# Feed-forward pieces issued in pairs between the attention steps of a fused transformer layer

**Profiler page.** How to read it: one execution, slowest core, us unless ns; L and a number is a source line. 1 busy time by engine, 2 the same in 40 slices (tenths; PEclk the granted TensorE clock), 3 DMA queues, 4 the chain that set the end, 5 groups by cost and what they waited for, 6 DMA issues and landing times.

```text
span 1262.2 us, 22903 instructions
## 1 busy us (share of the span) xinstructions
PE 1161.6 (92%) x8396; PEld 854.2 (68%) x8396; DVE 863.8 (68%) x2239; ACT 760.2 (60%) x1550; POOL 504.5 (40%) x469
## 2 busy tenths in 40 slices
PE   5777889989998999999998999999999999999997
PEld 4667666767776776767776776767756666666666
DVE  8864967586867767596766767578686667676623
ACT  3567356656675655666665655556666555566772
POOL 4434443424343343534434244543434244433343
PEclk9789999999999999999999999999999999999999
DMA  6106001323312133411412033312422033302001
GB/s 152 43 25 194 7 27 59 94 76 112 99 52 68 34 110 124 112 58 52 127 59 69 35 96 118 92 49 68 123 72 85 10 119 104 98 10 60 27 26 50
DMA packets 70319, 94.48 MB, mean 75 GB/s; under 512 B 9920, under 2 KB 56384, under 8 KB 70208
## 3 DMA queue, kind: packets, MB, share of 16 engines
q1 hardware_dynamic: 62544, 86.53, 23.0%
q10 hardware_dynamic: 7664, 6.49, 1.7%
HBM read 48.57 MB, written 44.04 MB: 73 GB/s over the span
## 4 chain that ended last, share of the span: by engine, by line
PE 66%; DVE 19%; DMA 6%; ACT 3%; issue 3%; POOL 2%; SPq 1%; POOLq 0%; ACTq 0%; DVEq 0%
PE bank L913 20%; PE bank L1076 10%; PE bank L1037 10%; PE bank L986 9%; PE bank L1022 8%; DVE MX L826 4%; DVE bank L828 4%; PE bank L968 3%; DMA QF<-in_L_attn_encodings 3%; PE bank L1009 2%; DMA QS<-qk_parts 2%; DVE A L879 2%; PE bank L978 2%; POOL A L610 1%; DVE A L873 1%
## 5 line engine op out<-in xcount | busy, mean ns | idle before, releaser
L680 ACT ACTIVATE PR<-bank 128x512 f32<-128x512 f32 (+3 forms) x768 | 369.9, 492 | 346.3 <-PE bank L1022 342.9
L610 POOL TENSOR_TENSOR A<-A,U 128x512 f32<-128x512 f32 x128 | 165.8, 1295 | 364.5 <-DVE A L879 364.5
L828 DVE CUSTOM_DVE_ANT_0 bank<-bank,causal 128x128 f32<-128x128 f32 (+3 forms) x512 | 248.6, 492 | 81.8 <-PE bank L986 79.4
L986 PE MATMUL bank<-KS,QS 96*128 96x512 bf16 (+3 forms) x768 | 238.9, 334 | 44.0 <-DVE MX L828 22.0
L1076 PE MATMUL bank<-WD,HI 128*128 128x256 f32 x1024 | 255.0, 315 | 19.1 <-POOL LO L615 18.7
L1022 PE MATMUL bank<-QS,KS 99*128 99x512 bf16 (+3 forms) x768 | 254.0, 337 | 5.3 <-DMA QS<-MT 3.9
L913 PE MATMUL bank<-xT,WG 128*128 128x256 f32 x1536 | 248.2, 300 | 5.3 <-DVE xT L787 5.3
L913 PE MATMUL bank<-xT,WU 128*128 128x256 f32 x1536 | 248.4, 300 | 0.0
L913 PEld LDWEIGHTS bank<-xT,WG 128*128 128x128 f32 x1536 | 209.4, 191 | 29.7 <-issue 19.7
L913 PEld LDWEIGHTS bank<-xT,WU 128*128 128x128 f32 x1536 | 208.0, 191 | 19.2 <-issue 9.5
L826 DVE TENSOR_REDUCE MX<-bank 128x1 f32<-128x512 f32 x256 | 175.6, 686 | 62.4 <-PE bank L986 61.1
(11 more groups left out here) (105 smaller groups left out, 1200.4 us busy)
## 6 DMA issues: line engine op xcount, KB each, us to landing
KS<-qk_parts SPq DMA_DIRECT2D x32, 384.0 KB, 6.0
QS<-qk_parts SPq DMA_DIRECT2D x32, 384.0 KB, 7.2
qk_parts<-PX SPq DMA_DIRECT2D x28, 384.0 KB, 2.6
head_outputs<-OD SPq DMA_DIRECT2D x32, 256.0 KB, 2.0
qk_parts<-PX SPq DMA_DIRECT2D x28, 256.0 KB, 3.0
xn_parts<-PX SPq DMA_DIRECT2D x12, 512.0 KB, 3.7
xT<-xn_parts ACTq DMA_DIRECT2D x12, 512.0 KB, 3.8
res<-in_L_attn_encodings SPq DMA_DIRECT2D x20, 256.0 KB, 3.0
```

The lines of the kernel that those rows point to most:

```text
L610: nc.gpsimd.tensor_tensor(A[:, i % 2, :], A[:, i % 2, :], U[:], ALU.mult).then_inc(product, 1)
L680: nc.scalar.activation(PR[:, t % 2, h, 0:512 - off], wbank[use % 2][:, 0:512 - off], ACT.Exp, scale=0.25).then_inc(w_free, 1)
L828: nc.vector.tensor_tensor_reduce(out=bank[:, 0:w], in0=bank[:, 0:w], in1=causal[:, 512 - w:], scale=1.0, scalar=LOWEST, op0=ALU.add, op1=A ...
L986: last = nc.tensor.matmul(dst[:, 0:k1 - k0], QS[0:KS_ROWS, g % 2, h, qb * P:(qb + 1) * P], KS[0:KS_ROWS, g % 2, h, k0:k1], start=True, sto ...
```

**Timings so far.**

- median of 3 runs: 1266.19 us (1264.62 to 1266.78)
- profiled execution, its own time: 1264.0 us
- its span: 1262.2 us
- TensorE matmul (PE) busy: 1161.6 us, 92%
- VectorE (DVE) busy: 863.8 us, 68%
- ScalarE (ACT) busy: 760.2 us, 60%
- GpSimd (POOL) busy: 504.5 us, 40%
- chain that ended last: PE 66%, DVE 19%, DMA 6%, ACT 3%, issue 3%, POOL 2%

**Computes.**

```python
xn = _layernorm(x)
# attention
qkv = xn @ w_attn + b_attn
scores = where(causal, q @ k.T / sqrt(16), -1e9)
attn = softmax(scores) @ v @ w_proj + b_proj
# feed-forward, Wg, Wu, Wd = LUT[codes] * scales
gate, up = xn @ Wg.T, xn @ Wu.T
gelu = tanh(0.7978845608 * (gate + 0.044715 * gate**3)) * gate * 0.5 + gate * 0.5
out = x + attn + (gelu * up) @ Wd.T
```

**Change tried.** The count of pieces due is rounded down to an even number, so that pieces are issued two at a time: the even one waits until the odd one is due, and then both halves of gate, of up or of down follow each other. The steps of other engines that belong to the pieces move with them. The last call asks for one more, so that an odd last piece is still issued. No step is added or taken away.

```diff
     def ffn_until(count):
-        while issued[0] < min(count, len(pieces)):
+
+        while issued[0] < min(count // 2 * 2, len(pieces)):
             steps.extend(pieces[issued[0]])
             issued[0] += 1
...
     ffn_until(issued[0] + 2)
     steps += [(name, *last, 1) for name in HEADS_STEPS] + [("fetch_group", NG - 1)]
-    ffn_until(len(pieces))
+    ffn_until(len(pieces) + 1)
```

**Effect.** Slower: a run takes 5.1% more time than it did.

The changed kernel took 1331.41 us (median of 4 runs, 1328.05 to 1334.04) against 1266.49 us before on the same chip: a ratio of 1.0508, with a 95% interval of 1.0483 to 1.0533. That is 64.9 us more, and above the forecast range. The profiled execution has a span of 1326.3 us against 1262.2 us. Lines after `ffn_until` are one higher than before: L987 is the scores, L1023 the weight matmuls, L914 gate and up, L1077 down.

What follows compares the result with a forecast made beforehand. The prediction took TensorE to set the pace, with no instruction removed, so only waits counted: about a third of 54 us at third scores, 18 us more, for 1284 us, range 1258 to 1310.

Steps and rivals of the forecast that it cites:

- No saving where two pieces touch: Feed-forward matmuls on TensorE: pairing saves nothing, since a 0.7 us piece already runs back to back with the attention matmuls.
- The third score waits for a bank: Scores on TensorE: the third is reached after 0.66 us, its bank free at 0.87 to 1.07 us, 0.2 to 0.4 short.
- a pair brings one late score, 180 in all, for 54 us at worst: Score banks: some 12 late third scores in each of 15 groups, 180 x 0.3 = 54 us at worst.
- VectorE empties both banks during the pair: VectorE, alone for 1.4 us per pair, empties both score banks, so part of the 22.0 us waited at scores disappears.
- narrow score blocks: Score maxima on VectorE: narrow blocks reduce faster, one reason to take only about a third of the 54 us.
- the wait for the low part would change little: TensorE before the down product: the 18.7 us wait should change little, lying mostly outside the stretch where attention runs.
- The strongest case for the other side: Free 1.4 us of VectorE and ScalarE per pair and later down remove most of both waits: 1250 us; faster 0.2.

**Why the prediction was right in direction and wrong in size.**

**The main cause.** Pairing the feed-forward pieces takes away the 0.7 us of independent matmuls that stood between attention steps, so the scores reach TensorE in bursts, and two PSUM banks that VectorE has to empty cannot take a burst of three or more. With the whole change the kernel lost 64.9 us (1331.41 against 1266.49). With the scores and the other users of those two banks put back between the halves of a pair, and everything else of the change left, it took 1292.76 us against 1268.77 us: 40.9 of the 64.9 us came back. Standstill of TensorE ahead of users of the score banks, worked out from the starts of the matmuls, went from 70.7 to 108.5 us with the change and to 65.2 us with the scores put back. During these standstills VectorE was at maxima for 24.6 us before, 54.8 us after and 27.7 us with the scores put back.

**No saving where two pieces touch: right.** In the changed kernel's trace a gate pair of twelve matmuls has the time from 710.92 to 712.42 us, 1.5 us with the end of the score ahead of it; a single piece took about 0.7 us before. All that pairing gave there is 3.2 us less standstill at gate and up (11.0 to 7.8 us).

**The third score waits for a bank: right.** In the 15 groups of the changed kernel 145 of the 248 scores that come third or later after feed-forward matmuls waited for more than 20 ns, and standstill at the score banks grew by 37.8 us in all.

**That a pair brings one late score, 180 in all, for 54 us at worst: wrong.** This is the step that failed. The sum took 12 bursts of three scores in each of 15 groups, each third score 0.3 us short, and kept a third of the 54 us, 18 us. In the trace of the changed kernel 297 users of the two banks come third or later: bursts run to four and more, up to seven, and qk, v, the projection and the others use these banks too (248 of the 297 are scores). TensorE stood still for 87 us ahead of them, 0.29 us each, against 12 us ahead of 41 such users before: 75 us more, where 54 was to be the worst.

**That VectorE empties both banks during the pair: mostly right, and the share by luck.** Standstill ahead of the first two users of a burst fell from 57 to 21 us (782 such users before, 524 after), and only 29 of 472 scores in these places still waited for more than 20 ns. That is 36 us given back, as much as the two thirds of 54 us that the prediction took off for this and for narrow score blocks; but it gave no working for that share. The net is 75 - 36 = 39 us (37.8 in the count by kind of user) and not 18. Single bursts are worse: a score issued just ahead of a gate pair, at 710.89 us, got its maximum only at 713.23 us, after the pair, as VectorE walks its own list in order and had a layer-norm step of 1.25 us, an older maximum of 0.68 us and a transpose of 0.69 us ahead of it.

**What the length of the maxima does.** With each taken over 128 columns in the kernel before and in the changed one alike (492 to 494 and 686 ns became about 295 and 287 ns), the third and later users cost 53 us and not 87; but the kernel before gained 25 us at its first two users, and the changed one was still 53.4 us slower (1285.41 against 1232.06 us).

**Two terms were missing from the sum.** The weight matmuls, grouped in the same way, now wait for ScalarE's Exp to free one of their two banks: 11.9 us more standstill (7.2 to 19.1), and it stayed at 16.6 us when the scores were put back. And the change moves the list of every engine, not TensorE's alone. With the pairs on the other engines alone the kernel took 1297.75 us against 1265.86, 31.9 us more, where nothing on TensorE had moved; with the pairs on TensorE alone, 1310.68 us, 44.8 us more.

**That the wait for the low part would change little: wrong for its share in the attention stretch.** The line of waits itself hardly moved (18.7 to 20.7 us), but standstill ahead of down went from 7.1 to 15.4 us there. That fits the chain to the low part, whose steps now stand next to those that feed them: ScalarE's idle time ahead of the high part rose from 79.1 to 113.2 us (kernel before, then the changed one):

```profile
L702 ACT ACTIVATE HI<-A 128x512 fp32r<-128x512 f32 x128 | 80.4, 628 | 79.1 <-POOL A L610 78.2
L703 ACT ACTIVATE HI<-A 128x512 fp32r<-128x512 f32 x128 | 80.6, 630 | 113.2 <-POOL A L611 113.1
```

With the other engines alone paired, where down kept its place, standstill ahead of down is 26.4 us, and its growth the largest share of that run's loss.

**The sum as it came out:** 37.8 (score banks) + 11.9 (weights) + 8.3 (down) - 4.1 (gate, up, values) = 53.9 us in the 15 groups, and 10.3 us at the two ends, against 18 us forecast. About 20 us of the miss lie in the count of late users, about 26 us in terms that the sum did not have. The strongest case for the other side, that free time on VectorE and ScalarE would take both waits away and bring 1250 us, did not come about: both waits grew.

**What the queue does with a late bank.** When a score waits, all that is behind it waits too: in the changed kernel's trace an up pair needs nothing from the score banks, and yet it starts only at 714.79 us, when the score ahead of it has gone at 714.75 us after 0.76 us of idle time. The Trainium skill states the same for the engine in "TensorE: Matmul & The Clock Gate", section "The mechanism": matmuls start and end in program order, with no reordering. This trace agrees.

**Not the clock.** The mean granted clock was 0.984 before and 0.979 after. At the lower of its two levels (1.2 and 2.4 GHz), half speed, that is 2 x 0.016 x 1262.2 = 40 us and 2 x 0.021 x 1326.3 = 56 us, most of it in the first 200 us; had TensorE been streaming in all of the difference, it would have lost 8 us.

What stays open: with the scores put back 24.0 us of the loss remain. By kind of user, 9.4 us more standstill than before lie ahead of the weights and 12.0 us ahead of down, 5.5 us less at the score banks, and about 10.6 us at the two ends. How the shares of the weights and of down divide between TensorE's order and that of the other engines was not separated, and putting the weights back as well was not tried. Of the ends, the 5.4 us ahead go with the pairing of the first 80 pieces: with pairs on TensorE alone or on the others alone, both from piece 80 on, the 15 groups begin at 157.4 and 158.2 us, as before (158.4), and not at 163.8 us. The 4.9 us behind were not looked into.

**What to carry to other kernels.**

On an engine that works in order, independent matmuls between steps that share a short ring of banks are not a break in the flow; they are the time in which the ring is emptied. Before grouping equal work, count how many users of each ring then stand together, of every kind and up to the longest burst, and charge each one beyond the depth of the ring. Then test the count on the whole trace, by the place in the burst: one stretch of a timeline can be an exception. And where one list orders several engines, give one engine the new list and the others the old: two runs show what a reordering costs by engine, though the two need not add up (44.8 and 31.9 us here, of 64.9).

**What was not expected of the hardware.**

The idle time in the list of waits is too small for scores, since the ends of matmuls are modelled: before the change the page has 44.0 us of idle time ahead of scores in the whole span, for all causes (22.0 and 5.0 us of it for the two maxima), while 53.9 us are left ahead of scores in the 15 groups alone when each matmul is charged the spacing that it has in an undisturbed stream. TensorE's busy time even rose from 1161.6 to 1176.6 us with the same 8396 matmuls.

A VectorE step of the layer norm on two elements per partition (L763) took 1.25 us at 710.84 us in the changed kernel; its 13 executions there took 158 to 1254 ns, with a median of 171. This long one ended as a product on GpSimd did, which is this line of GpSimd's timeline (start, us):

```profile
710.67 1.39 POOL L611 TENSOR_TENSOR A<-A,U 128x512 f32<-128x512 f32 x1 [6.50 <-DVE A L880]
```

VectorE's step lasts from 710.84 to 712.09 us, GpSimd's product to 712.06 us. It is no single case: six of the 13 began while GpSimd was at a product of two tensors, took 1.02 to 1.25 us and ended 26 to 28 ns after that product; the other seven took 158 to 171 ns. In the kernel before, eight of 13 are long in the same way (0.99 to 1.25 us), so this is no cost of the change. The Trainium skill, "SBUF — State Buffer", section "SBUF: two separate sides", states that GpSimd shares one pair of ports with a VectorE instruction in a two-port mode, or with two inputs in SBUF, as an exclusive lock, held for a whole instruction. These times agree; in which mode the step ran stands in no row here.
